# Cross-attention rotary terms read from the other half of the partitions, without rotated projections

**Trace summary.** One profiled execution on the slowest core, in us unless ns is written; L12 is line 12 of the kernel. 1 busy time (PEld: TensorE's weight loads), 2 busy tenths in 40 slices (PEclk: granted clock), 3 DMA queues, 4 the chain that ended last, 5 costly groups with the idle time before them and its releaser, 6 DMA issues. The chain is left out here.

```text
span 1306.2 us, 25103 instructions
## 1 busy us (share of the span) xinstructions
PE 1005.1 (77%) x9215; PEld 611.0 (47%) x9217; DVE 801.0 (61%) x2009; ACT 679.5 (52%) x1433; POOL 401.9 (31%) x506
## 2 busy tenths in 40 slices
PE   2269999999837888958999998438777778792784
PEld 2235777777723434425676676213334335341343
DVE  5646666666236676537777866535466657657565
ACT  1116666666522565647787786325555555561221
POOL 0057777777233121024421212511113222201000
PEclk9969999999867999978899999567889889996976
DMA  5400000000023222012000000252342422300001
GB/s 142 74 9 2 2 1 0 0 0 2 2 39 51 36 39 38 4 49 65 17 1 1 1 1 1 33 74 40 38 57 37 59 43 43 51 3 1 1 0 32
DMA packets 52303, 35.45 MB, mean 27 GB/s; under 512 B 12599, under 2 KB 49644, under 8 KB 52076
## 3 DMA queue, kind: packets, MB, share of 16 engines
q1 hardware_dynamic: 52204, 34.14, 15.4%
HBM read 11.51 MB, written 1.05 MB: 10 GB/s over the span
## 5 line engine op out<-in xcount | busy, mean ns | idle before, releaser
L1213 DVE TENSOR_REDUCE self_peak<-self_scores 128x4 f32<-128x1024 f32 (+1 forms) x96 | 116.6, 1222 | 93.8 <-PE self_scores L1264 93.7
L1122 ACT ACTIVATE self_probs<-self_scores 128x1024 f32<-128x1024 f32 x96 | 98.3, 1024 | 97.8 <-PE self_scores L1264 95.9
L579 ACT ACTIVATE seg_probs<-seg_scores,seg_neg_peak 128x80 f32<-128x80 f32 x256 | 80.5, 327 | 82.5 <-DVE seg_neg_peak L640 82.5
L531 POOL TENSOR_TENSOR seg_swapped<-seg_swapped,table 128x256 f32<-128x256 f32 x128 | 99.8, 780 | 68.4 <-DVE seg_swapped L637 68.4
L1700 DVE TENSOR_TENSOR moe_h_low<-moe_h,moe_h_high 128x512 fp32r<-128x512 f32 x128 | 86.9, 687 | 51.8 <-ACT moe_h_high L1610 51.3
L1213 DVE TENSOR_REDUCE cross_peak<-cross_scores 128x4 f32<-128x1024 f32 x64 | 77.9, 1223 | 38.5 <-PE cross_scores L1264 37.5
L1601 ACT ACTIVATE moe_h<-moe_h,b 128x512 f32<-128x512 f32 x128 | 84.3, 659 | 24.4 <-PE moe_h L1754 20.6
L685 PE MATMUL seg_proj<-seg_xs,seg_w_qkv 128*128 128x256 f32 x256 | 91.1, 444 | 7.6 <-ACT seg_xs L563 6.3
L1122 ACT ACTIVATE cross_probs<-cross_scores 128x1024 f32<-128x1024 f32 x64 | 65.4, 1023 | 49.2 <-PE cross_scores L1264 49.0
L1610 ACT ACTIVATE moe_h_high<-moe_h 128x512 fp32r<-128x512 f32 x128 | 76.6, 599 | 4.0
L1573 POOL TENSOR_TENSOR moe_acc<-moe_scaled,moe_acc 128x512 f32<-128x512 f32 x28 | 36.3, 1295 | 133.3 <-DVE moe_scaled L1712 133.2
(11 more groups left out here) (407 smaller groups left out, 2627.6 us busy)
## 6 DMA issues: line engine op xcount, KB each, us to landing
stack<-cross_part SPq DMA_DIRECT2D x96, 64.0 KB
self_raw<-self_part SPq DMA_DIRECT2D x96, 64.0 KB
stack<-self_part SPq DMA_DIRECT2D x96, 64.0 KB
moe_raw<-in_L_ffn_W SPq DMA_DIRECT2D x16, 256.0 KB, 2.6
seg_w_qkv<-in_L_attn_W_qkv SPq DMA_DIRECT2D x1, 1536.0 KB
self_v_raw<-self_vT SPq DMA_DIRECT2D x16, 64.0 KB
out<-x SPq DMA_DIRECT2D x1, 1024.0 KB
self_y_raw<-self_oT_own SPq DMA_DIRECT2D x32, 24.0 KB
```

Source lines behind the costliest of these rows:

```text
L531: pool.tensor_tensor(swapped[:, r, :], swapped[:, r, :], chip["seg_sin"], ALU.mult).then_inc(sin_ready, 1)
L579: ins = act.activation(probs[:, r, i, :], scores[n % 2][:, A_KEYS * i:A_KEYS * i + A_KEYS], ACT.Exp, bias=neg_peak[:, r, i:i + 1], accum_o ...
L1122: act.activation(probs[:, u % RING, :], pairs[pair_of["exp", g, n]][:], ACT.Exp, scale=w["scale"])\
L1213: dve.reduce_max(to, heads, AX.X).then_inc(max_free, 1)
```

**Old kernel.**

- median of 3 runs: 1307.24 us
- profiled execution, its span: 1308.03 us, 1306.2 us
- PE, PEld busy: 1005.1 us (77%), 611.0 us (47%)
- DVE busy: 801.0 us (61%)
- ACT, POOL busy: 679.5 us (52%), 401.9 us (31%)
- `cross_term`, `self_term` on DVE: 32 and 32 instructions of some 0.48 us

**Task.**

```python
def _rotate_half(x):
    x1, x2 = jnp.split(x, 2, axis=-1)
    return jnp.concatenate([-x2, x1], axis=-1)
q = proj(query, Wq, bq)      # x @ W.T + bias, split into 16 heads of 8
k = proj(key, Wk, bk)
q = q * cos + _rotate_half(q) * sin
k = k * cos + _rotate_half(k) * sin
scores = jnp.einsum('bhqd,bhkd->bhqk', q, k) / math.sqrt(DK)
```

**Patch.** The two rotated projections of a step are gone. The sine terms are computed from the plain projections, with the input partitions of the other half: each sine term is now two instructions of 64 partitions, each reading projection, bias and sine table there. As the sine is read from the other half, its sign is the opposite one, and GpSimd subtracts where it added. The weights of the rotated projections are still prepared. VectorE has six term instructions a step where it had four, TensorE two products where it had four.

```diff
@@ GpSimd, proj
-  pool.tensor_tensor(full[:, n, :], term[:, n, 0, :], term[:, n, 1, :], ALU.add).then_inc(full_ready, 1)
+  pool.tensor_tensor(full[:, n, :], term[:, n, 0, :], term[:, n, 1, :], ALU.subtract).then_inc(full_ready, 1)
@@ VectorE, proj
-  for n in range(4):
-      c = SEQ * (n % 2)
-      ins = dve.scalar_tensor_tensor(out=term[:, n // 2, n % 2, :], in0=heads[:, n // 2, c:c + SEQ],
-                                     scalar=w["bias"][:, n:n + 1], in1=w[("cos", "sin")[n % 2]][:, :],
-                                     op0=ALU.add, op1=ALU.mult)
+  for n in range(2):
+      dve.scalar_tensor_tensor(out=term[:, n, 0, :], in0=heads[:, n, 0:SEQ],
+                               scalar=w["bias"][:, 2 * n:2 * n + 1], in1=w["cos"][:, :],
+                               op0=ALU.add, op1=ALU.mult)
+      for at in (0, 64):
+          there = slice(64 - at, 128 - at)
+          ins = dve.scalar_tensor_tensor(out=term[at:at + 64, n, 1, :], in0=heads[there, n, 0:SEQ],
+                                         scalar=w["bias"][there, 2 * n:2 * n + 1], in1=w["sin"][there, :],
+                                         op0=ALU.add, op1=ALU.mult)
   ins.then_inc(proj_free, 1)
@@ TensorE, proj
-  mm(out[:, n, 0:SEQ], w["w_" + name][:], src, start=True, stop=False)
-  ins = mm(out[:, n, SEQ:2 * SEQ], w["w_" + name + "_rot"][:], src, start=False, stop=True)
+  ins = mm(out[:, n, 0:SEQ], w["w_" + name][:], src, start=True, stop=True)
```

**Outcome.** The edit hardly moved the run time (+0.47%).

The changed kernel took 1311.97 us (median of 16 runs, 1306.05 to 1320.48); the kernel before took 1306.99 us beside it (16 runs, 1303.41 to 1311.4). The ratio is 1.0047, 95% interval 1.0028 to 1.0066: slower by 5.0 us by the medians and by some 6 us by the ratio, where 5 us less had been forecast. A step is counted from its first projection to the first projection of the next; the steady steps are the fifth to the seventh of the first cross-attention, where the kernel before ran at full clock.

A forecast was written before the change was run, and what follows sets the result against it. The prediction took TensorE to set the pace where the change acts; gains of 1.6 us in the first stage and 3.6 us in the second sum to 5.2 us, from 1307.24 to about 1302 us, range 1295 to 1309 us.

The forecast's parts named there:

- TensorE sets the pace where the change acts: Where the change acts: TensorE works in order, is busy most of every step, and other engines mostly wait for its scores.
- Two products are worth 0.86 us a step: TensorE, all 16 steps: two fp32 products removed at about 0.43 us each, 13.8 us of its work in all.
- Six terms take 2.45 us, 0.8 us more than four: VectorE's terms each step: pitch about 0.4 us if half the partitions cost as much as all; four took 1.66 us.
- The terms end at nearly the same time as before, so the first stage gains 0.2 us a step: First stage: terms begin 0.86 us earlier, last 0.8 us longer; saved time mostly becomes TensorE's wait; gain 1.6 us.
- The second stage keeps 0.45 us a step: Second stage: no such wait after the terms shown, later TensorE waits take part back; gain 3.6 us.
- The opposite way: 64-partition instructions reading across halves cost more than estimated; 0.4 us lost a step, about 1313.5 us; slower by over 0.3%: 0.13.
- The other way named: VectorE's extra 0.8 us delays maxima and normalisations TensorE awaits; 0.4 us lost a step, about 1313.5 us; slower chance 0.13.

**Why the prediction was wrong.**

**TensorE sets the pace where the change acts: held.** With TensorE's part of the change alone (two products, and four terms of 128 partitions that leave the halves unexchanged) a steady step of the first cross-attention, one of its fifth to seventh, went from 21.69 to 20.83 us, by the 0.86 us that the two products take, and the kernel took 1293.17 us beside 1307.60 us for the kernel before.

**Two products are worth 0.86 us a step: held at full clock, and left out what they are worth at half clock.** The first four steps of the first cross-attention run at a mean clock of 0.68. There the four products of a step took up to 3.78 us and the two up to 2.08 us, a saving of 1.7 us. The prediction priced all 16 steps at the full clock. In a kernel with the same six term instructions, but all starting at partition 0 (it leaves out half of the sine term), the stretch between the first and the fifth projection, where these steps lie, took 66.95 us, 69.51 us before the change; a steady step there took 21.60 us, 21.69 us before.

**Six terms take 2.45 us, 0.8 us more than four: this is the step that failed.** The count was right and the pitch (the time from start to start) was not. The prediction took a pitch of about 0.4 us from four instructions that all start at partition 0, where each begins 0.08 us before the last one has ended. In the changed kernel each of the six starts on other partitions than the one before it, as input or as output; they begin 0.50 us apart, and the six take 2.97 us, 1.31 us more than the four. That six instructions of the same widths that all start at partition 0 have the forecast pitch was measured: they took 2.43 us, and that kernel 1303.08 us (ratio 0.9944, 0.9921 to 0.9966). Thus the main cause of the slower kernel is the lost overlap: 0.54 us a step (2.97 - 2.43), and 8.9 us between the medians of that kernel and the changed one (1311.97 us).

The Trainium skill has the rule behind these starts, in "VectorE: DVE Perf Modes", section "Two Vector instructions with no wait between them": "A held instruction starts only when every earlier Vector instruction has finished", and held is, among others, one whose inputs or output start in another quadrant of 32 partitions than the last ones did in the same memory. By that rule, the trace agrees: all of the changed kernel's gaps inside the block are long, and with equal starts side by side only two are, which gave the 2.66 us measured. All moves here were by 64 partitions; no run here moves by 32.

By the medians the outcome is made up so, from 1307.60 us for the kernel before (1306.99 us in the runs beside the changed kernel): the two products less take 14.4 us off (1293.17 us, four runs), the two further instructions put 9.9 us on even when all six overlap (1303.08 us), and the lost overlap the other 8.9 us (1311.97 us). The 8.9 us are not simply 16 times 0.54 us. In one trace of each kernel, the stretch from the first to the last projection of the first cross-attention grew by 5.0 us with the lost overlap (131.8 to 136.8 us), the fall of the clock told below included, and that of the second by 1.3 us (140.2 to 141.5 us); where the rest lies was not found.

That 1303.08 us comes close to the forecast of 1302 us is in part luck. With the forecast pitch the first stretch became 2.8 us shorter (134.6 to 131.8 us), where 1.6 us had been forecast for its stage, and the second 1.8 us longer (138.4 to 140.2 us), where its stage was to become 3.6 us shorter.

**The terms end at nearly the same time as before, so the first stage gains 0.2 us a step: fell with that.** From the start of the projections to the end of the last term the stretch was 3.69 us before and is 4.14 us after, at full clock. TensorE meets that end in every steady step of the first cross-attention; its wait went from 0.74 to 2.06 us, and the step from 21.69 to 22.14 us. The way of comparing (when does the last term end, and who waits for it) was the right one: with 1.13 us for the projections, 0.04 us to the first term and the six terms at 2.97 us it gives the 4.14 us.

**The second stage keeps 0.45 us a step: wrong in sign.** No matmul had waited there for a term; in the changed kernel four do, 3.8 us in all. The stretch between the stage's first and last projection grew from 138.4 to 141.5 us. With all six starting at partition 0 it was 140.2 us, and these waits were 2.3 us, so the short block does not bring the expected gain there either; with four terms and two products it was 135.2 us. TensorE also waits 7.4 us there for the transfer of the row maxima, where it had waited 1.3 us. That wait is not the terms' doing: with four terms and two products it was 6.1 us, with six terms and all four products 2.4 us. In these traces it came with the removed products: it takes back part of what they save. All these are single traces, in which the granted clock differs too; how large each part is over many runs was not measured.

**The opposite way was named, but its price was not split rightly.** The prediction held that 64-partition instructions that read across halves might cost more. Each lasts what others do (0.48 us). And they overlap with their like: in the order cosine, cosine, two writing the lower half, two writing the upper, the block took 2.66 us and the kernel 1306.39 us, which can't be told from the kernel before (ratio 1.0002, 0.9974 to 1.0030).

The other way named, VectorE's extra work itself, did cost: a steady step took 20.83 us with four terms and 21.60 us with six that overlap, 0.77 us more, and the kernel 9.9 us more.

**A cost that was not foreseen: the clock.** In two of three steady steps of the first cross-attention the granted clock fell from 2.4 to 1.2 GHz for some 3 us after the 2.06 us wait, at 0.6 us a step. It isn't the missing work: with VectorE's part alone (the six terms, all four products kept) it fell in all three, and that kernel took 1329.22 us beside 1307.60 us; with TensorE's part alone it fell in none.

**What to carry to other kernels.**

When instructions of one engine overlap in the trace, their pitch (0.39 us here) and not their length (0.48 us) is the price of one more, but only of one more of the same kind: before splitting an operation by partitions, look whether neighbours start on the same partitions, and put equal starts side by side. Where the pacing engine next waits for the reader of its products, trading its work for work of another engine pays only if the stretch from the first product to the end of its last reader gets shorter; add up that stretch. Where the pacing engine's clock is already low, its products are worth more: the two removed here 1.7 us at half clock and 0.86 us at full clock.

**What the runs showed of the hardware that was not expected.**

- Moving the start partition by 64 between successive VectorE instructions costs about 0.11 us each time for fp32 operands of 256 columns read from PSUM (0.50 us from start to start against 0.39 us), whether the inputs move, the output, or both. Reading one half of the partitions and writing the other within an instruction costs nothing that shows.
- TensorE's clock in the steady steps of the first cross-attention, by the length of its wait for the terms: 0.74 us, never fell in three steps (the kernel before, and TensorE's part alone); 1.52 us (all starts at partition 0), never in three; 1.75 us (like starts side by side), in two of three; 2.06 us, in two of three in the changed kernel and in three of three with VectorE's part alone. A fall took 0.6 us from the step. The same wait had both outcomes, so the wait alone does not settle it.
